# Inverting the 16-row diagonal blocks as two halves of 8 on GpSimd, with another order of calls in the attention loop

**Trace summary.** How to read it: one execution, slowest core, us unless ns; L and a number is a source line. 1 busy time by engine, 2 the same in 40 slices (tenths; PEclk the granted TensorE clock), 3 DMA queues, 4 the chain that set the end, 5 groups by cost and what they waited for, 6 DMA issues and landing times. The chain is left out here.

```text
span 1755.1 us, 36945 instructions
## 1 busy us (share of the span) xinstructions
PE 1405.5 (80%) x11688; PEld 1288.9 (73%) x11688; DVE 1227.9 (70%) x3235; ACT 874.3 (50%) x1725; POOL 990.8 (56%) x1719
## 2 busy tenths in 40 slices
PE   7666884887368999989899899998999608885885
PEld 7665783887357888878888788887888607874875
DVE  5763552554458999989899899998998444542553
ACT  2215552653236666656566565565655216543552
POOL 4662553455346667676675767757677133552545
PEclk7557996999569999999999999999999859996998
DMA  7437655562011122122312222122212346646551
GB/s 213 150 107 230 214 198 192 202 228 75 14 24 39 37 54 67 39 70 60 78 46 59 62 68 64 43 78 58 72 48 67 112 136 228 205 158 235 194 187 55
DMA packets 224026, 195.90 MB, mean 112 GB/s; under 512 B 105556, under 2 KB 186714, under 8 KB 223840
## 3 DMA queue, kind: packets, MB, share of 16 engines
q1 hardware_dynamic: 190560, 117.21, 23.5%
q0 software_dynamic: 24576, 67.94, 10.5%
q10 hardware_dynamic: 8704, 8.39, 1.5%
HBM read 103.68 MB, written 96.10 MB: 114 GB/s over the span
## 5 line engine op out<-in xcount | busy, mean ns | idle before, releaser
L1563 DVE SCALAR_TENSOR_TENSOR raw_w<-attn_raw,taps,raw_w 128x256 f32<-128x256 f32 x576 | 250.6, 493 | 22.5 <-ACT raw_w L1971 11.3
L468 PE MATMUL ffn_both<-ws,ffn_xhi 128*128 x1152 | 212.3, 298 | 2.9 <-issue 1.6
L468 PEld LDWEIGHTS ffn_both<-ws,ffn_xhi 128*128 128x128 f32 x1152 | 172.6, 201 | 10.4 <-issue 9.9
L457 PE MATMUL ffn_both<-ident,ffn_xb 128*128 128x128 f32 x576 | 86.1, 296 | 116.6 <-ACT ffn_xb L752 91.6
L2225 POOL TENSOR_TENSOR attn_inv<-attn_inv,attn_term 64x14 f32<-64x14 f32 (+6 forms) x448 | 150.4, 336 | 35.1
L2222 POOL TENSOR_TENSOR attn_term<-attn_small,attn_inv 64x14 f32<-64x14 f32 (+6 forms) x448 | 140.5, 314 | 35.1
L457 PEld LDWEIGHTS ffn_both<-ident,ffn_xb 128*128 128x128 f32 x576 | 70.4, 152 | 122.2 <-ACT ffn_xb L752 75.5
L1202 PE MATMUL attn_fr<-attn_xhi,wqkv 128*128 128x256 f32 x768 | 149.7, 298 | 9.0 <-ACT attn_bth L1978 7.5
L491 PE MATMUL ffn_yb<-ws,ffn_hhi 128*128 x576 | 131.3, 310 | 23.2 <-issue 12.3
L662 DVE TENSOR_TENSOR ffn_hid<-ffn_both,ffn_sil 128x512 f32<-128x512 f32 x72 | 49.6, 689 | 123.5 <-ACT ffn_sil L764 101.0
L491 PEld LDWEIGHTS ffn_yb<-ws,ffn_hhi 128*128 128x128 f32 x576 | 102.6, 207 | 32.2 <-issue 32.1
(11 more groups left out here) (309 smaller groups left out, 4150.5 us busy)
## 6 DMA issues: line engine op xcount, KB each, us to landing
ffn_more_rows<-second_rows SPq DMA_DIRECT2D x56, 259.0 KB
ffn_xb<-second_rows SPq DMA_DIRECT2D x48, 259.0 KB
raw_w<-second_rows SPq DMA_DIRECT2D x40, 259.0 KB
ffn_more_rows<-first_rows SPq DMA_DIRECT2D x64, 131.0 KB
ffn_xb<-in_L_attn_x_dram SPq DMA_DIRECT2D x8, 1024.0 KB, 6.4
attn_xin<-x_after_first ACTq DMA_DIRECT2D x32, 256.0 KB, 2.7
attn_xres<-x_after_first SPq DMA_DIRECT2D x32, 256.0 KB
x_after_attention<-attn_xres SPq DMA_DIRECT2D x32, 256.0 KB, 2.2
```

The lines of the kernel that those rows point to most:

```text
L457: last = pe.transpose(tr[:, q, j * P:(j + 1) * P], xs[:, k % 2, j, q * P:(q + 1) * P], ident[:])
L468: last = pe.matmul(hp[:, j, :], (xhi, xlo)[b][:, k % 2, q, j * P:(j + 1) * P], ws[:, bass.ds(experts[j], 1), a, q].rearrange("p o d -> p ( ...
L1563: dve.scalar_tensor_tensor(acc[:, j, r], raw[:, j, r, :, tap:tap + P], taps[:, j, r, tap:tap + 1], acc[:, j, r], ALU.mult, ALU.add)\
```

**Old kernel.**

| what | before |
|---|---|
| time, median of 3 runs | 1756.18 us (1755.89 to 1758.7) |
| profiled execution: time, span | 1756.83 us, 1755.1 us |
| busy over the whole span: PE, DVE, ACT, POOL | 1405.5, 1227.9, 874.3, 990.8 us |
| granted clock, mean of the span | 0.889 |
| substitution on GpSimd, both lines together (L2222, L2225), x448 each | 140.5 + 150.4 us, mean 314 and 336 ns |
| convolution taps on DVE (L1563), x576 | 250.6 us, mean 493 ns |
| one inversion: first subtraction to end of the last copy | 822.67 to 835.37 us of the span |
| two starts of an inversion one after the other | 822.67, 848.76 us |

**Reference program.**

```python
x = x + 0.5 * ffn(layernorm(x), gate_w, w1, w2, w3)      # top 2 of 8 experts
x = x + attn(layernorm(x), Wq, Wk, Wv, Wb, conv_q_w, conv_k_w, conv_v_w, rms_w, Wo)
x = x + 0.5 * ffn(layernorm(x), gate_w, w1, w2, w3)

# attn: H = 4 heads of D = 64; q, k, v = silu(causal conv of 4 taps (x @ W)), q and k normed; beta = sigmoid(x @ Wb)
def step(S, ch):                                         # per chunk of C tokens
    Q, K, V, bt = ch
    A = eye(C) + tril((K * bt) @ K.T, -1)
    T = inverse of A (unit lower triangular)
    mid = T @ (V * bt) - (T @ (K * bt)) @ S.T
    O = Q @ S.T + tril(Q @ K.T) @ mid
    return S + mid.T @ K, O
# O: rms norm over D, @ Wo
```

**Change tried.** GpSimd no longer substitutes over 16 rows. Both 8x8 blocks on the diagonal of a 16x16 block are inverted at once (12 dependent instructions), and the 8x8 block below them comes from a product of three, each product being one multiplication of 512 elements per partition and three pairwise additions. Two more buffers hold products and sums, and the tiles get a row pitch that lets both halves be one access pattern. The semaphore total of one inversion is 22 instead of 30. The same diff reorders the calls in the bodies of all five engines.

```diff
         cc = sb("cc", [P, 4, 2, H])
         vtok = sb("vtok", [P, 2 * DM])
-        small = sb("small", [BP, SB, SB])
-        term = sb("term", [BP, SB, SB])
-        inv = sb("inv", [BP, 2, SB, SB])
+        HB = SB // 2
+        small_sb = sb("small", [BP, 2 * (HB * SB + HB)])
+        inv_sb = sb("inv", [BP, 2 * (HB * SB + HB)])
+        small, inv = (t[:, 0:SB * SB].rearrange("p (r c) -> p r c", c=SB) for t in (small_sb, inv_sb))
+        small_halves, inv_halves = (
+            t[:].rearrange("p (b q) -> p b q", b=2)[:, :, 0:HB * SB].rearrange("p b (r c) -> p b r c", c=SB)[:, :, :, 0:HB]
+            for t in (small_sb, inv_sb))
+        inv_turned = sb("inv_turned", [BP, SB, SB])
+        term = sb("term", [BP, 2, HB, HB])
+        parts = sb("parts", [BP, HB, HB, HB])
+        sums4 = sb("sums4", [BP, HB, HB, HB // 2])
+        sums2 = sb("sums2", [BP, HB, HB, HB // 4])
+        below8 = sb("below8", [BP, HB, HB])
 
 
 
...
         TERMS = [(0, 0), (0, 1), (1, 0)]
-        SOLVE = 2 * SB - 2
...
 
             def body(f, g, t, s, u, v):
+                if s:
+                    load_residual(s)
                 if g:
                     spread_blocks(g)
+                    take_blocks(g)
+                if v and v[1] == 1:
+                    load_batch(v)
                 if s:
-                    load_residual(s)
+                    store_result(s)
+                if g:
+                    collect_inverses(g)
                 if s and isinstance(s[0], int) and s[0] == NS - 1:
                     load_weights()
-                if g:
-                    take_blocks(g)
-                if s:
-                    store_result(s)
-                if v and v[1] == 1:
-                    load_batch(v)
-                if g:
-                    collect_inverses(g)
...
             def body(f, g, t, s, u, v):
+                if s:
+                    state_in(s, v)
+                    out_in(s)
+                if f:
+                    x_turn(f)
                 if g:
                     if isinstance(g[0], int) and g[0] == 0:
                         pe.wait_ge(masks, 1)
                         pe.wait_ge(zeroed, 1 + ZEROED)
                     gram(g, 0)
                 if s:
-                    state_in(s, v)
-                if f:
-                    x_turn(f)
-                if s:
-                    out_in(s)
+                    mids(s)
+                if t and isinstance(t[0], int) and t[0] == 0:
+                    column_sums()
                 if g:
                     gram(g, 1)
-                if s:
-                    mids(s)
                 if f:
                     qkv(f, 0)
                 if s:
@@ -1479,34 +1490,32 @@
                     first_products16(t)
                 if f:
                     qkv(f, 1)
-                if t and isinstance(t[0], int) and t[0] == 0:
-                    column_sums()
                 if s:
                     state_out(s)
                 if t:
                     second_products16(t)
                 if f:
                     beta_rows(f)
-                if u:
-                    gate_turn(u)
                 if t:
                     first_products32(t)
-                if s:
-                    out_turn(s)
                 if f:
                     qkv(f, 2)
                 if t:
                     second_products32(t)
                 if s:
-                    out_project(s)
+                    out_turn(s)
+                if u:
+                    gate_turn(u)
                 if t:
                     first_products64(t)
                 if u:
                     gate_products(u, v)
+                if v and v[1] == 3:
+                    positions(v, u)
                 if f:
                     beta_turn(f)
-                if v and v[1] == 3:
-                    positions(v, u)
+                if s:
+                    out_project(s)
                 if t:
                     second_products64(t)
                 if f:
...
             def body(f, g, t, s, u, v):
                 more = f and not (isinstance(f[0], int) and f[0] + 1 >= NS)
+                if v and v[1] == 3:
+                    gate_scores(v)
+                if s:
+                    remainder(s)
+                if v and v[1] == 2:
+                    gate_second(v)
                 if g:
                     if isinstance(g[0], int) and g[0] == 0:
                         dve.wait_ge(masks, 1)
@@ -1860,69 +1875,61 @@
                 if f:
                     x_low(f)
                     history(f)
-                    if isinstance(f[0], int) and f[0] == 0:
-                        clear_buffers()
-                if s:
-                    remainder(s)
+                if more:
+                    norm_stats(after(f))
                 if g:
                     gram_out(g, 1)
+                if v and v[1] == 1:
+                    gate_norm(v)
                 if t and isinstance(t[0], int) and t[0] == 0:
                     column_sums_out()
-                if v and v[1] == 3:
-                    gate_scores(v)
-                if v and v[1] == 2:
-                    gate_second(v)
-                if v and v[1] == 1:
-                    gate_norm(v)
                 if u:
                     gate_stats(u)
-                if v and v[1] == 3:
-                    gate_row_ends(v)
-                if v and v[1] == 1:
-                    gate_first(v)
-                if more:
-                    norm_stats(after(f))
                 if f:
                     conv(f, 0, 1)
+                    conv(f, 0, 2, 3)
                 if s:
                     out_norm(s)
                 if t:
                     first_out16(t)
-                if f:
-                    conv(f, 0, 2, 3)
+                if v and v[1] == 3:
+                    gate_row_ends(v)
                 if s:
                     state_add(s)
                 if t:
                     second_out16(t)
-                if more:
-                    norm_in(after(f))
-                if s:
-                    out_scale(s)
+                if v and v[1] == 1:
+                    gate_first(v)
                 if f:
                     conv(f, 1, 1, 2)
                 if t:
                     first_out32(t)
                 if f:
                     conv(f, 1, 3)
+                    if isinstance(f[0], int) and f[0] == 0:
+                        clear_buffers()
+                if s:
+                    out_scale(s)
+                if more:
+                    norm_in(after(f))
+                if t:
+                    second_out32(t)
                 if s:
                     out_low(s)
-                if t:
-                    second_out32(t)
                 if f:
                     conv(f, 2, 1, 2)
                     conv(f, 2, 3)
+                    betas(f)
+                if v and v[1] == 3:
+                    gate_ends(v)
+                if u:
+                    gate_products_out(u, v)
                 if t:
                     scale_inverse(t)
                 if v and v[1] == 3:
-                    gate_ends(v)
+                    gate_places(v)
                 if s:
                     residual(s)
-                if f:
-                    betas(f)
-                if u:
-                    gate_products_out(u, v)
-                if v and v[1] == 3:
-                    gate_places(v)
                 if t:
                     second_out64(t)
...
             def body(f, g, t, s, u, v):
                 more = f and not (isinstance(f[0], int) and f[0] + 1 >= NS)
+                if more:
+                    load_x(after(f))
+                if t:
+                    side_by_side(t)
                 if f:
                     x_high(f)
-                if t:
-                    side_by_side(t)
-                if more:
-                    load_x(after(f))
                 if s:
                     mid_out(s)
                 if f:
@@ -2091,27 +2098,27 @@
                     out_squares(s)
                 if t:
                     first_rows(t)
-                if v and v[1] == 2:
-                    gate_exps(v)
                 if f:
+                    raw_out(f, 1)
                     silus(f, 0)
-                    raw_out(f, 1)
+                    tap0(f, 1)
                     beta_tanh(f)
-                    tap0(f, 1)
                 if t:
+                    inverses32(t)
                     rows32(t)
-                    inverses32(t)
-                if s:
-                    out_high(s)
                 if f:
                     raw_out(f, 2)
                     tap0(f, 2)
-                    silus(f, 1)
+                if s:
+                    out_high(s)
                 if u:
                     gate_turned(u)
                 if t:
                     first_out64(t)
+                if v and v[1] == 2:
+                    gate_exps(v)
```

(66 more changed lines are left out.)

**Outcome.** Slower: a run takes 5.0% more time than it did.

The changed kernel takes 1844.49 us (1835.35 to 1852.13, 10 runs) against 1756.04 us (1749.33 to 1765.82, 10 runs) in the same comparison: 1.0504 of the time before, 95% interval [1.0476, 1.0532]. The profiled execution has a span of 1834.7 us.

The account below looks back on a forecast made before the run. The prediction took VectorE to bound the attention's full turns, with only its idle time to win. About 15 us of waits plus 3 us at the column sums gave 1756 - 18 = 1738 us, range 1719 to 1757 us.

Parts of the forecast that it names:

- VectorE sets the pace: Full turns of the attention: VectorE is busy 208.25 of 220 us, against 205.10 for TensorE and 148.21 for GpSimd.
- The change takes no work from VectorE, so it can only return its idle time: Full turns of the attention: the most the change can win is VectorE's idle time, about 5% of the stretch.
- Alone the inversion would be worth nearly nothing: GpSimd's inversion without the new order: it saves perhaps 1 to 1.5 us a turn on an engine with slack.
- An inversion gets 1 to 1.5 us shorter: GpSimd, each turn: 8.2 us of instructions against 9.1, and a few gaps fewer.
- The new order gives back 15 of 38.1 us of waits, and 3 of 8.6 at the start: VectorE's waits: about 15 us from output squares (17.2), first taps (11.3), taps without releaser (9.6); 3 from column sums (8.6).
- The way to a slower kernel that the forecast named, at 1766 us: Blocks reach GpSimd later or output projection waits behind gates: net 0.3 us in 32 turns; slower by over 0.2%: 0.13.

**Why the prediction was wrong.**

The forecast was 1738 us, with a range of 1719 to 1757 us; measured are 1844.49 us, slower by 5.0%.

**The main cause.** Each of the two products of the new inversion has a GpSimd multiplication of 512 elements per partition and additions of 256, 128 and 64. A VectorE instruction with both operands in SBUF that begins while one of the long ones runs doesn't finish before that one has: between 640 and 1300 us all 36 taps of the convolution that began under a multiplication ended 0.28 to 0.29 us after it. Those beside the second multiplication took 1732 ns in the mean for 476 alone, those beside an addition of 256 took 945. Of what the taps lost in this stretch, 56 of 63 us were lost beside the products, and 7 beside the first subtraction of the inversion. VectorE's 576 taps grew from 250.6 to 322.6 us (+72.0), and the 64 scalings from 758 to 1014 ns each (+16 us if all 64 do as those between 640 and 1300 us); together 88 us. The medians lie 88.5 us apart, the two profiled executions 79.6 us. VectorE already had little slack (41.3 us idle of 660 before, 33.6 after), so nearly all of it showed. The inversion alone, in the old order, took 1.0599 of the time; the new order alone, with the old inversion, 0.9977; and cutting the products into pieces of 128 elements halved the loss to 1.0256, although GpSimd then needed 1.5 us more for each inversion.

The Trainium skill says so in "GPSIMD Engine Reference", section 8, Key points: GpSimd shares its SBUF interfaces with VectorE, and contention comes with VectorE instructions in a two-port mode or with two SBUF inputs. The traces agree for two SBUF inputs: the taps went from 476 to 1732 ns beside the second multiplication. But not every GpSimd instruction brings it: beside a GpSimd instruction that raises 8 elements per partition to a power and takes 1.67 us, the same taps took 480 ns. For one input, there is the copy of the convolution's history: with a product of 512 elements beside it, it went from 0.18 to 1.03 us. That an fp32 copy within SBUF can run in such a mode is stated by the Trainium skill in "VectorE: DVE Perf Modes", section "Mode 2×_2P — use both read ports for one tensor"; that this copy did so is not shown by a run here, only that it was held.

Step by step:

- "VectorE sets the pace" was right: it is busy 208.25 of 220 us before and 208.23 after.
- "The change takes no work from VectorE, so it can only return its idle time" was the step that failed. It counted instructions, and those stayed at 3235; it took their durations as fixed. They rose by 86.6 us through what another engine did.
- "Alone the inversion would be worth nearly nothing" therefore has the wrong sign and size: alone it costs 6.0%, 102.2 us, of which 71.7 us are a busier VectorE and the rest is idle time whose cause is open. Its price was read as GpSimd's time, where there was slack, and not as the time for which it keeps VectorE out.
- "An inversion gets 1 to 1.5 us shorter" was wrong too: 12.7 us in the mean before, 12.9 after. A multiplication of 512 elements was taken at 1.05 us, from one of 128x512, and took 1.54 to 1.57; a product's three additions were taken at 1.5 us and take about 1.8 (837 and 509 ns, and 354 to 475 for the last); the turned copy went from 614 to 844 ns.
- "The new order gives back 15 of 38.1 us of waits, and 3 of 8.6 at the start" was wrong. In the changed kernel the wait for the squares of the output fell from 17.2 to 5.8 us, and the one of 9.6 us without a releaser and the one for the column sums are gone; the first taps' wait for ScalarE stayed (10.1 us for 11.3, of which only 0.9 lay between 640 and 1300 us in the kernel before). With the new order alone, VectorE was idle for 44.0 of 660 us for 41.3 before: other waits came, for the squares of q and k (11.2 us), in front of the state's addition (6.2 us) and for the gram (4.5 us). A wait that the order removes from an engine's list is not time won when the next call isn't ready either.
- The way to a slower kernel that the forecast named, at 1766 us, rested on a later gram and projection. Slower it was, but the new order alone is 0.9977 [0.9951, 1.0003] and costs nothing. The true way was not among those considered, though the trace of before holds a hint: the norm's instructions (SBUF to SBUF) took 571 ns in the mean where they stood beside GpSimd's subtraction of 256 elements, 13 times in 640 to 1300 us, and 407 ns elsewhere.

What stays open: why the new inversion costs 1.06 in the old order and 1.05 in the new, how the hold is shared out when many short GpSimd instructions alternate with taps, and why a long GpSimd instruction of 8 elements doesn't hold.

**What to carry to other kernels.**

Where VectorE has no slack, a GpSimd instruction is priced by what VectorE does beside it and not only by GpSimd's own idle time: here one of 14 to 56 elements cost a tap 0 to 45 ns in the mean, and one of 512 cost up to 1.3 us. Before work is merged into fewer, longer GpSimd instructions, look at whether VectorE then reads PSUM or SBUF alone. One product of 512 elements a turn, added to the kernel before, cost 1.1% among the taps, 1.1% beside a copy within SBUF, and 0.2% [-0.1, 0.5] where VectorE read PSUM. If it must be SBUF, cut the long ones: products in pieces of 128 elements gave back half of the loss. In the trace, compare mean and longest duration of an unchanged instruction before looking for waits: no list of waits shows this loss.

**What the runs showed of the hardware that was not expected.**

- For multiplications and additions the hold is about the GpSimd instruction's duration less 0.3 us for a tap that begins right after it: an instruction of 1.55 us adds up to 1.3 us to a tap of 0.47, one of 0.79 us adds 0.47, one of 0.47 us adds 0.14, one of 0.35 us adds 0.03 to 0.05. The 28 short instructions of a turn before were nearly free: with them the taps took 493 ns in the mean.
- Duration alone doesn't make the hold. Raising 8 elements per partition to a power took GpSimd 1.67 us (1.79 us in the kernel before), and the taps beside it took 480 ns (479).
- A tap that began 0.22 to 0.23 us before GpSimd's multiplication was not held (473 to 481 ns), and the multiplication then took 1.59 to 1.63 us.
- A VectorE instruction of 512 elements that reads one of its two operands from PSUM (`attn_otlo`, the low part of the output) was not held: 692 ns beside a multiplication of 512 elements and 692 without, both in the changed kernel.
- A copy of 36 elements within SBUF was held much as a tap of 256 elements was: 1.03 us for 0.18.
- 512 elements with operands read in order took GpSimd 1.03 us, the same number with a turned and broadcast operand 1.54 to 1.57 us in the mean (1.49 to 1.52 in the 17 that overlap `attn_otlo`).
